# Layer-0 attention in chunks over two shared transpose banks, and context K and V in plain fp32

## The chip, the cores and the metric

The kernel runs on the eight cores of one Trainium2 chip. Each core does the same program on its own four of the 32 batches, with no traffic between cores. The metric is device time in microseconds of the slowest core. A core has TensorE (PE, products and transposes), VectorE (DVE), ScalarE (ACT), GpSimd (POOL) and SyncE (SP), which here issues nearly all loads; each engine works through its own queue in order and waits on semaphores.

## The reference

```python
x = x + _L0_xattn_ref(_layernorm(x), ctx, ctx, Wq, Wk, Wv, Wo, bo, g)     # linear attention
x = x + _L0_ffn_ref(_layernorm(x), A, B, Wr, br)                            # 8 low-rank experts, soft router
x = x + _L1_xattn_ref(_layernorm(x), ctx, Wq, Wk, Wv, Wo, q_norm_w, k_norm_w)
x = x + _L1_ffn_ref(_layernorm(x), w_q, scales)                             # 512x512, block-scaled integers
# _L0_xattn_ref, x seen as (b, c=64, n=512):
#   qh = softmax(Wq q over a head's 64 channels) * SCALE ; kh = softmax(Wk k over n) ; vh = Wv v
#   out = Wo (kh vh^T)^T qh + bo, then divided by its norm over c, times g
# _L1_xattn_ref: 32 query heads, 8 key/value heads of 128, keys and values from [context ; latents]
#   k = rms_norm(kv @ Wk), q = rms_norm(q @ Wq), softmax(q k^T / sqrt(128)) v, then @ Wo
```

Per core x is 256 rows by 512, handled as two pairs p = 0, 1 of two batches each (128 rows).

## The kernel before, in words

Layer 0: for a pair p and each of four chunks j of 128 channels, `project_k:p.j` and `project_q:p.j` make K and Q, the maximum is taken on DVE, exp on ACT (`exp_k`, `exp_q`), Q is divided by its sums (`normalise_q`, POOL). `transpose_k:p.j.b` and `transpose_q:p.j.b` (four 128x128 transposes each, b a batch) turn these round; ACT copies each out (`copy_k`, `copy_q`). `context:p.j` multiplies the turned K by the context, `mix:p` joins that with the product of Wv and Wo (`value_output`), `output:p` multiplies by Q. A transpose step turns the columns of chunk j of all four exps, so the first one of a pair waits for all four chunks. K's transposes all go through the PSUM bank `tkp`, Q's through `tqp`. Then comes a chain on few rows: `store_output`, `square`, `sum_squares`, root, `widen_norm`, first residual, `y_root`, `normalise_y`, `transpose_y`, `router_and_low`, `router_exp`, `scale_low`, `transpose_low`, `ffn_output`, second residual, `z_root`, `normalise_z`, `transpose_z`, `z_high`, `z_low`.

Layer 1: products with accuracy near fp32 are made as three products (`three_products`, high by high, high by low, low by high) of operands split in two fp32r parts: ACT writes the high part, DVE or POOL the low one. `context_project:g` makes the context's keys and values of kv group g (0 to 7) that way: the weights arrive in one of four buffers `raw_kv`, ACT's `weights:g` (L770) and DVE's `weights:g` (L1174) split them into `stage`, and the context itself is split once (`context_high`, `context_low`). `context_evacuate`, `context_root`, `context_values`, `context_scale` and `context_keys` put the result in place. The attention has 16 steps i (group i // 2, pair i % 2): `keys_values`, `queries`, `transpose_keys`, `transpose_queries`, `scores`, `transpose_probs`, `attend`, `output_project`, with the weights of a group split in quarters by `kq_high` (ACT) and `kq_low` (POOL), `wo_high` (ACT) and `wo_low` (DVE).

The order on each engine is written by hand: a list (`PE_ORDER` and so on) up to step 3, a loop for steps 4 to 13, and a second list for the end. SP waits for all projections before it loads `raw_kq`, because that tile shares memory with layer 0's tiles.

## Time and profile before

| | |
|---|---|
| median of 3 runs | 287.91 us (287.05 to 287.99) |
| profiled execution, its own time | 287.59 us |
| its span, first to last instruction, slowest core | 285.5 us |
| the other cores' spans | 281.9 to 284.9 us |
| granted clock, mean of a core | 0.994 to 1.000 |

The page shows one execution on the slowest core. Matmuls are pipelined: a row's duration runs to the modelled end of the last product, so the cost of a step in a full queue is the difference of two starts. Busy time is the union of such durations.

### The profile page before, as it was taken

The page shows a single profiled execution, that of the slowest core. Times are in us where ns is not written, and L with a number is a line of the kernel's source. Part 1 is how long each engine was busy: PE and PEld are TensorE (multiplying, and loading weights), DVE is VectorE, ACT ScalarE, POOL GpSimd, SP SyncE. Part 2 cuts the span into 40 slices and gives each one's busy share as a digit, 9 for nine tenths or more (in the row PEclk, how much of TensorE's full clock was granted, in tenths as well). Part 3 has the DMA queues.
Part 4 walks back from the last instruction along what each step waited for, and adds up shares of the span by engine and source line. Part 5 has one row for each costly group of instructions (what it writes and reads, how often), then busy time and mean ns, then how long its engine had stood idle before and what let it go on. Part 6 is the DMA issues. An engine that isn't in the chain of part 4 may idle for free.

```text
span 285.5 us, 4775 instructions; the slowest of 8 cores (281.9 to 285.5 us)
## 1 busy us (share of the span) xinstructions
PE 260.1 (91%) x1558; PEld 203.3 (71%) x1558; DVE 194.6 (68%) x358; ACT 195.2 (68%) x506; POOL 160.4 (56%) x182
## 2 busy tenths in 40 slices
PE   0697888889999799999999999999999999999895
PEld 0233335347666687998898888988898889887774
DVE  0479766886645877578778675857675767787563
ACT  2257576775777674899977878787878787777320
POOL 1100640167407754898897868776877686412830
PEclk9999899999999999999999999999999999999999
DMA  5980002008020273126451454235514520832001
GB/s 123 273 285 20 0 3 73 1 0 291 5 76 0 75 245 126 34 90 216 143 158 34 178 184 171 75 125 187 180 21 168 187 73 2 243 128 73 0 3 73
DMA packets 9529, 31.01 MB, mean 109 GB/s; under 512 B 1568, under 2 KB 1824, under 8 KB 9504
## 3 DMA queue, kind: packets, MB, share of 16 engines
q1 hardware_dynamic: 9216, 30.17, 32.0%
q10 hardware_dynamic: 288, 0.52, 0.8%
q8 instruction: 13, 0.21, 0.3%
q14 instruction: 12, 0.10, 0.1%
HBM read 30.17 MB, written 0.52 MB: 108 GB/s over the span
## 4 chain that ended last, share of the span: by engine, by line
PE 52%; ACT 4%; DVE 2%; issue 2%; POOL 2%; ACTq 0%; DVEq 0%
PE tqp L1351 5%; PE tqp L1353 5%; PE tqp L1352 5%; PE op L1351 5%; PE op L1352 5%; PE op L1353 5%; PE kp L564 5%; PE qp L576 2%; PE kp L548 2%; PE gmp L1353 2%; PE gmp L1352 2%; PE gmp L1351 2%; PE qp L1351 2%; PE qp L1353 2%; PE qp L1352 2%
## 5 line engine op out<-in xcount | busy, mean ns | idle before, releaser
L973 POOL TENSOR_TENSOR l_wkq<-raw_kq,l_wkq 128x768 fp32r<-128x768 f32 x32 | 58.8, 1845 | 11.9 <-ACT l_wkq L805 11.9
L933 POOL TENSOR_TENSOR qn<-qn,qrec 128x1024 f32<-128x1024 f32 x8 | 15.3, 1910 | 26.4 <-DVE qrec L1089 26.4
L859 ACT ACTIVATE p_exp<-kp,bias 128x128 f32<-128x128 f32 x64 | 22.8, 370 | 9.0 <-DVE bias L1240 9.0
L805 ACT ACTIVATE l_wkq<-raw_kq 128x768 fp32r<-128x768 f32 x32 | 26.9, 844 | 0.2
L1351 PE MATMUL tqp<-l_wo,oT 128*128 128x512 f32 x64 | 26.5, 415 | 0.5 <-issue 0.5
L1351 PE MATMUL op<-l_wkq,latent_t 128*128 128x512 f32 x64 | 26.5, 414 | 0.1
L1352 PE MATMUL op<-l_wkq,latent_t 128*128 128x512 f32 x64 | 25.3, 395 | 0.0
L1353 PE MATMUL tqp<-l_wo,oT 128*128 128x512 f32 x64 | 25.2, 394 | 0.0
L1353 PE MATMUL op<-l_wkq,latent_t 128*128 128x512 f32 x64 | 25.2, 394 | 0.0
L1352 PE MATMUL tqp<-l_wo,oT 128*128 128x512 f32 x64 | 24.9, 389 | 0.0
L1223 DVE TENSOR_REDUCE q_ss<-q_sq 128x4 f32<-128x512 f32 x16 | 10.9, 683 | 19.1 <-ACT q_sq L835 19.1
L998 POOL TENSOR_TENSOR p_norm<-p_exp,prec 128x512 f32<-128x512 f32 x16 | 19.8, 1238 | 7.4 <-DVE prec L1246 7.4
L363 PE MATMUL kp<-cn,l_wk 64*128 64x512 f32 x32 | 13.8, 856 | 9.4 <-DMA l_wk<-in_l_wk 6.8
L702 ACT ACTIVATE kexp<-kp,knmax 128x512 f32<-128x512 f32 x16 | 10.9, 685 | 12.3 <-DVE knmax L1069 12.1
L1351 PE MATMUL gmp<-l_wkq,latent_t 128*128 128x256 f32 x64 | 18.7, 293 | 0.0
L1069 DVE TENSOR_REDUCE knmax<-kp 128x2 f32<-128x1024 f32 x8 | 9.7, 1216 | 12.6 <-PE kp L363 12.6
L1353 PE MATMUL gmp<-l_wkq,latent_t 128*128 128x256 f32 x64 | 18.2, 285 | 0.0
L1352 PE MATMUL gmp<-l_wkq,latent_t 128*128 128x256 f32 x64 | 18.1, 283 | 0.0
L564 PEld LDWEIGHTS kp<-kT_all,l_qT 128*128 128x128 f32 x128 | 16.3, 191 | 1.6 <-issue 0.7
L564 PE MATMUL kp<-kT_all,l_qT 128*128 128x128 f32 x128 | 17.0, 276 | 0.3 <-issue 0.3
L980 POOL TENSOR_TENSOR q_r<-q_ms,consts 128x4 f32<-128x4 f32 x16 | 16.5, 1034 | 1.3
L979 POOL TENSOR_TENSOR q_ms<-q_ss,consts 128x4 f32<-128x4 f32 x16 | 7.3, 459 | 17.0 <-DVE q_ss L1223 17.0
(223 smaller groups left out, 815.4 us busy)
## 6 DMA issues: line engine op xcount, KB each, us to landing
raw_kq<-in_l_w SPq DMA_DIRECT2D x16, 768.0 KB, 4.9
raw_kv<-in_l_w SPq DMA_DIRECT2D x8, 512.0 KB, 8.3
obuf<-in_l_w SPq DMA_DIRECT2D x8, 512.0 KB, 4.9
raw_wo<-in_l_w SPq DMA_DIRECT2D x8, 512.0 KB, 3.8
raw_kq<-in_f_wq SPq DMA_DIRECT2D x3, 256.0 KB, 4.9
raw_kq<-in_f_sc SPq DMA_DIRECT2D x3, 256.0 KB, 5.6
cn<-in_ctx SPq DMA_DIRECT2D x2, 256.0 KB, 6.3
xres<-in_x SPq DMA_DIRECT2D x2, 256.0 KB, 7.2
```

The source lines that it names most:

```text
L363: nc.tensor.matmul(kp[b], wk_raw[rows(b), j * P:(j + 1) * P], cn[p][rows(b), :], start=True, stop=True).then_inc(S["k_proj"], 1)
L564: mm = nc.tensor.matmul(sp_[:, at:at + P], qT[:, b, half * P:(half + 1) * P], keys(i, b), start=True, stop=True)
L702: nc.scalar.activation(kexp[b][:, j, :], kp[b], ACT.Exp, bias=knmax[:, p, b, j:j + 1], accum_out=ksum[:, p, b, j:j + 1]).then_inc(S["k_exp ...
L805: nc.scalar.activation(kq(group, 0, q * KQ_PIECE, KQ_PIECE), raw_piece(raw_kq, q, KQ_PIECE), ACT.Copy).then_inc(S["kq_high"], 1)
L859: last = nc.scalar.activation(pe_[:, a, :], sp_[:, a * P:(a + 1) * P], ACT.Exp, bias=bias[:, a:a + 1], scale=L1_SCALE, accum_out=psum_[:, ...
L933: nc.gpsimd.tensor_tensor(heads(qn[:, :, j, :]), heads(qn[:, :, j, :]), spread(qrec[:, p, :, j, :], L0_DH), ALU.mult).then_inc(S["q_norm"], 1)
L973: nc.gpsimd.tensor_tensor(kq(group, 1, q * KQ_PIECE, KQ_PIECE), raw_piece(raw_kq, q, KQ_PIECE), plain(kq(group, 0, q * KQ_PIECE, KQ_PIECE) ...
L980: return nc.gpsimd.tensor_tensor(root[:], mean[:], consts[:, 0:n], ALU.pow)
L998: nc.gpsimd.tensor_tensor(pn[:], pe_[:], spread(prec[:], P), ALU.mult).then_inc(S["p_normed"], 1)
L1351: nc.tensor.matmul(out, stationary[0], moving[0], start=first, stop=False)
L1352: nc.tensor.matmul(out, stationary[0], moving[1], start=False, stop=False)
L1353: return nc.tensor.matmul(out, stationary[1], moving[0], start=False, stop=last)
```

## The change

It takes the 5 parts below together. (1) `context_project` multiplies plain fp32 `cT` by the raw fp32 weights, eight products for a group where there were 24; the splits of weights and context are gone, `raw_kv` has eight buffers, in the memory that `l1_wo0` and `l1_wo1` use later, and results go to bank `op` for groups 0 to 3, to the `qp` banks for 4 to 7. (2) A transpose step turns the four column blocks of chunk j alone and so waits for that chunk only; b = 0 goes through `tkp`, b = 1 through `tqp`, for K and Q alike; `context:p.j` becomes four accumulations of 128 columns for each batch, and `value_output` and `mix` write both halves of the rows. (3) PE first makes nine 128x128 fp32 products of the constant `same_batch`. (4) x is loaded ahead of the context rows, all loads of `raw_kv` and of group 0's `raw_kq` are issued at once, and layer 0's working tiles share memory with `w_kq` and later ones instead. (5) The loop of steps 4 to 13 and the end lists are written out as one list for each engine, in another order.

```diff
-    project_k:0.0 project_k:0.1 project_q:0.0 value_output project_k:0.2 project_q:0.1 project_k:0.3 project_q:0.2
...
+    project_k:0.0 project_q:0.0 value_output transpose_k:0.0.0 transpose_k:0.0.1 project_k:0.1 project_q:0.1
+    context:0.0 context_project:0 transpose_k:0.1.0 transpose_k:0.1.1 project_k:0.2 project_q:0.2 context_keys:0
+    transpose_q:0.0.0 transpose_q:0.0.1 context_project:1 transpose_k:0.2.0 transpose_k:0.2.1 project_k:0.3
...
-        chain_bank, context_banks = kp, [query_banks[0], query_banks[1], tqp]
...
+        transpose_banks, mix_banks, chain_bank = [tkp, tqp], [op0, gmp], kp
+        context_banks = [op0] * 4 + query_banks * 2
...
-                at_least(sp, S["ckv_low"], group - RAW_STAGES + 1)
-                sp.dma_start(raw_kv[group % RAW_STAGES][:], w_d[group, :, 0:KV_COLS]).then_inc(
-                    S[f"kv_in{group % RAW_STAGES}"], 16)
+                sp.dma_start(raw_kv[group][:], w_d[group, :, 0:KV_COLS]).then_inc(S[f"kv_in{group}"], 16)
...
-            sp.wait_ge(S["q_proj"], 2 * HC * HP)
-            sp.wait_ge(S["k_proj"], 2 * HC * HP)
...
+            pe.wait_ge(S["ones_ready"], 1)
+            for _ in range(WARM_PRODUCTS):
+                nc.tensor.matmul(gmp[:, 0:P], same_batch[:], same_batch[:], start=True, stop=True)
+
...
-                if j == 0:
-                    pe.wait_ge(S["q_norm"], HC * (p + 1))
-                at_least(pe, S["qt_copied"], at_pair(p, j, b))
+                pe.wait_ge(S["q_norm"], HC * p + j + 1)
+                pe.wait_ge(S["kt_copied"], min(at_pair(p, j, b) + 2, 2 * (HC * HP - 1) + b) + 1)
+                if p == HP - 1 and j == HC - 1:
+                    pe.wait_ge(S["qt_copied"], at_pair(p, j, b) - 1)
                 for c in range(HC):
-                    mm = nc.tensor.transpose(tqp[:, c * P:(c + 1) * P], qn[:, b, c, j * P:(j + 1) * P], ident[:])
+                    mm = nc.tensor.transpose(transpose_banks[b][:, c * P:(c + 1) * P],
+                                             qn[:, b, j, c * P:(c + 1) * P], ident[:])
                 mm.then_inc(S["tq_done"], 1)
...
-                if j == 0:
-                    pe.wait_ge(S["k_exp"], at_pair(p, HC - 1, b) + 1)
-                at_least(pe, S["kt_copied"], at_pair(p, j, b))
+                pe.wait_ge(S["k_exp"], at_pair(p, j, b) + 1)
+                if p == 0 and j == 1:
+                    pe.wait_ge(S["kt_copied"], b + 1)
+                at_least(pe, S["qt_copied"], at_pair(p, j, b) - 3)
                 for c in range(HC):
-                    mm = nc.tensor.transpose(tkp[:, c * P:(c + 1) * P], kexp[b][:, c, j * P:(j + 1) * P], ident[:])
+                    mm = nc.tensor.transpose(transpose_banks[b][:, c * P:(c + 1) * P],
+                                             kexp[:, b, j, c * P:(c + 1) * P], ident[:])
...
-                for b in range(2):
-                    mm = nc.tensor.matmul(gmp[rows(b), :], cT[p][:, j, (1 - b) * SEQ:(2 - b) * SEQ], kT[j % 2][b][:],
-                                          start=(j == 0), stop=(j == HC - 1))
+                for c in range(HC):
+                    for b in range(2):
+                        mm = nc.tensor.matmul(gmp[rows(b), j * P:(j + 1) * P],
+                                              cT[p][:, c, (1 - b) * SEQ:(2 - b) * SEQ],
+                                              kT[j % 2][b][:, c * P:(c + 1) * P], start=(c == 0), stop=(c == HC - 1))
...
+                    for r in range(2):
+                        for b in range(2):
+                            mm = nc.tensor.matmul(mix_banks[b][rows(r), c * SEQ:(c + 1) * SEQ],
+                                                  gsb[rows(b), c * P + r * SEQ:c * P + (r + 1) * SEQ],
+                                                  wvo[rows(b), (2 * c + r) * SEQ:(2 * c + r + 1) * SEQ],
+                                                  start=True, stop=True)
...
                 if group == 0:
+                    pe.wait_ge(S["wvo_ready"], 1)
+                if group == 1:
+                    pe.wait_ge(S["ckt_copied"], 1)
+                if group == 2:
+                    pe.wait_ge(S["o_stored"], 1)
+                if group == 3:
+                    pe.wait_ge(S["ckt_copied"], 3)
+                if group == 4:
                     pe.wait_ge(S["q_sub"], HC * HP)
-                if group == 2:
-                    pe.wait_ge(S["qt_copied"], 2 * HC * HP)
-                pe.wait_ge(S["ckv_low"], group + 1)
-                at_least(pe, S["ckt_copied"], group - 2)
...
+                if group >= 6:
+                    pe.wait_ge(S["ckt_copied"], group - 1)
+                pe.wait_ge(S[f"kv_in{group}"], 16)
                 for p in range(HP):
                     if group == 0:
...
-                        mm = three_products(nc, context_kv(group)[:, p, :],
-                                            [context_t[:, p, c, part, :] for part in range(2)],
-                                            [stage(group, part)[:, c * 256:(c + 1) * 256] for part in range(2)],
-                                            c == 0, c == HC - 1)
+                        mm = nc.tensor.matmul(context_kv(group)[:, p, :], cT[p][:, c, :],
+                                              raw_kv[group][:, c * 256:(c + 1) * 256], start=(c == 0),
+                                              stop=(c == HC - 1))
...
-            raw_kv = [sb(f"raw_kv{j}", [P, KV_COLS], FP32, early) for j in range(RAW_STAGES)]
-        w_o = [sb("l1_wo0", [P, 2, O_COLS], FP32R), w_o1]
+            raw_kv = [sb(f"raw_kv{g_}", [P, KV_COLS], FP32, early) for g_ in range(L1_KV)]
+        w_o = [sb(f"l1_wo{j}", [P, 2, O_COLS], FP32R) for j in range(2)]
```

The first place is PE in layer 0 of pair 0. Before, from project_k:0.3 (`cn,l_wk`) on (`kexp` is the exp of K, `kT` its turned copy, `cT` the turned context, `xn` the normalised x):

```order
L363 MATMUL kp<-cn,l_wk 128x512 x2
L352 MATMUL qp<-l_wq,xn 128x512 x2
L381 MATMUL tkp<-ident,kexp 128x128 x8
L363 MATMUL kp<-cn,l_wk 128x512 x2
L352 MATMUL qp<-l_wq,xn 128x512 x2
L381 MATMUL tkp<-ident,kexp 128x128 x8
...
L381 MATMUL tkp<-ident,kexp 128x128 x8
L393 MATMUL gmp<-kT,cT 64x512 x2
L381 MATMUL tkp<-ident,kexp 128x128 x8
```

Now, from the first transposes on, ahead of project_k:0.1:

```order
L409 MATMUL tkp<-ident,kexp 128x128 x4
L409 MATMUL tqp<-ident,kexp 128x128 x4
L388 MATMUL kp<-cn,l_wk 128x512 x2
L377 MATMUL qp<-l_wq,xn 128x512 x2
L423 MATMUL gmp<-kT,cT 64x128 x8
L540 MATMUL op<-raw_kv,cT 128x256 x8
...
L518 MATMUL op<-ident,context_ks 128x128 x2
L398 MATMUL tkp<-ident,qn 128x128 x4
L398 MATMUL tqp<-ident,qn 128x128 x4
L540 MATMUL op<-raw_kv,cT 128x256 x8
```

Each chunk's transposes follow its own projection, and a context_project (the `raw_kv` rows) stands in between.

The second place is PE from output:1 on (`qT,mT`), through the small steps of pair 1's chain. Before; the cuts leave out the rows of the three products of context_project:2 and :3:

```order
L422 MATMUL op<-qT,mT 64x512 x8
L1351 MATMUL tqp<-l_wo,context_t 128x256
...
L465 MATMUL kp<-ident,low 128x128
L433 MATMUL kp<-same_batch,sq 128x2 x4
L470 MATMUL kp<-ffn_out,lowT 128x512
...
L441 MATMUL kp<-ident,wide 128x128 x4
L476 MATMUL kp<-ident,normalised 128x128 x4
```

Now, from ffn_output:0 (`ffn_out,lowT`) to context_project:7:

```order
L505 MATMUL kp<-ffn_out,lowT 128x512
L457 MATMUL op<-qT,mT 64x512 x8
L518 MATMUL qp<-ident,context_ks 128x128 x2
L468 MATMUL kp<-same_batch,sq 128x2 x4
L540 MATMUL qp<-raw_kv,cT 128x256 x8
L476 MATMUL kp<-ident,wide 128x128 x4
L511 MATMUL kp<-ident,normalised 128x128 x4
L540 MATMUL qp<-raw_kv,cT 128x256 x8
L484 MATMUL kp<-ident,normalised 128x128 x4
L518 MATMUL qp<-ident,context_ks 128x128 x2
L493 MATMUL kp<-ffn_in,wide 128x136 x4
L540 MATMUL qp<-raw_kv,cT 128x256 x8
```

Context_project:2, :3 and :4 have moved ahead of output:1, and :5, :6 and :7 fill the chain.

The third place is ACT in the same chain, around router_exp:1 (`e,small<-logit`). Before (from copying y to context_evacuate and context_keys):

```order
L732 ACTIVATE normalised<-xres,yr 128x512
L739 ACTIVATE wide<-kp 128x512
L770 ACTIVATE l_wo<-raw_kv 128x1024
L744 ACTIVATE e,small<-logit,small 128x8
L789 ACTIVATE context_ks,context_ss<-qp 128x128 x2
L793 ACTIVATE v_all<-qp 64x2x128 x2
L778 ACTIVATE kT_all<-tqp,qk 128x4x64
L751 ACTIVATE lowT<-kp 128x128
```

Now:

```order
L757 ACTIVATE normalised<-xres,yr 128x512
L764 ACTIVATE wide<-kp 128x512
L788 ACTIVATE latent_t<-kp 128x4x128
L796 ACTIVATE kT_all<-qp,qk 128x4x64
L835 ACTIVATE l_wo<-obuf 128x512 x2
L807 ACTIVATE context_ks,context_ss<-qp 128x128 x2
L811 ACTIVATE v_all<-qp 64x2x128 x2
L769 ACTIVATE e,small<-logit,small 128x8
L776 ACTIVATE lowT<-kp 128x128
L823 ACTIVATE l_wkq<-raw_kq 128x768
L843 ACTIVATE k_sq,k_ss<-gmp 128x128
```

Two copies of layer 1's output weights (`l_wo<-obuf`) and one context_evacuate stand in front of router_exp:1, where a weight split of the context (`l_wo<-raw_kv`) stood.

## Rows read from the trace of the kernel before

**Rows 1.** The page, busy time, share and instructions of the engines.

```profile
PE 260.1 (91%) x1558; PEld 203.3 (71%) x1558; DVE 194.6 (68%) x358; ACT 195.2 (68%) x506; POOL 160.4 (56%) x182
```

**Rows 2.** Stretches: length, busy PE, PEld, DVE, ACT, POOL, clock, DMA.

```profile
6.80:22.00 15.20, 12.53 (x39) 5.28 (x40) 8.98 (x12) 6.19 (x17) 0.75 (x2) 1.00 0.88 271
22.00:58.00 36.00, 29.66 (x148) 12.95 (x148) 28.38 (x37) 25.22 (x48) 9.57 (x7) 0.95 0.05 16
58.00:88.50 30.50, 28.38 (x196) 18.79 (x192) 19.30 (x37) 20.19 (x41) 16.34 (x16) 1.00 0.25 87
88.50:117.60 29.10, 26.21 (x196) 23.71 (x194) 20.87 (x42) 20.72 (x54) 18.57 (x28) 1.00 0.31 109
117.60:144.20 26.60, 26.34 (x172) 22.89 (x170) 19.03 (x41) 24.02 (x77) 24.05 (x27) 1.00 0.40 130
144.20:153.80 9.60, 9.60 (x62) 8.54 (x61) 7.72 (x14) 7.43 (x21) 8.44 (x8) 1.00 0.44 137
...
22.00:27.70 5.70, 3.74 (x18) 1.44 (x16) 5.58 (x6) 4.94 (x9) 0.00 (x0) 0.98 0.01 4
27.70:31.00 3.30, 3.30 (x10) 1.35 (x8) 1.93 (x3) 0.00 (x0) 1.90 (x1) 0.52 0.00 0
```

**Rows 3.** Timeline of PE, its first products: start, duration.

```profile
6.77 2.08 PE L363 MATMUL kp<-cn,l_wk 64*128 64x512 f32 x4 [6.77 <-DMA l_wk<-in_l_wk]
```

**Rows 4.** Timeline of PE from 38 to 44 us.

```profile
38.31 1.08 PE L393 MATMUL gmp<-kT,cT 128*64 128x512 f32 x4
39.31 1.13 PE L363 MATMUL kp<-cn,l_wk 64*128 64x512 f32 x4
40.38 0.66 PE L372 MATMUL tqp<-ident,qn 128*128 128x128 f32 x4
...
43.31 0.66 PE L372 MATMUL tqp<-ident,qn 128*128 128x128 f32 x4 [0.69 <-ACT qT L669]
```

**Rows 5.** Timeline of PE, output:1 and context_project:2.

```profile
84.95 3.65 PE L422 MATMUL op<-qT,mT 128*64 128x512 f32 x16
88.53 0.38 PE L1351 MATMUL tqp<-l_wo,context_t 128*128 128x256 f32 x1
...
91.48 0.27 PE L465 MATMUL kp<-ident,low 128*128 128x128 f32 x1
```

**Rows 6.** Timeline of PE, one step of scores, plain fp32.

```profile
125.00 1.05 PE L564 MATMUL kp<-kT_all,l_qT 128*128 128x128 f32 x8
125.89 0.38 PE L483 MATMUL tqp<-ident,context_ks 128*128 128x128 f32 x2
```

**Rows 7.** Groups by line: busy, mean ns; idle before, releaser.

```profile
L675 ACT ACTIVATE kT<-tkp 128x512 f32<-128x512 f32 x16 | 9.5, 596 | 9.4 <-PE tkp L381 9.3
...
L770 ACT ACTIVATE l_wo<-raw_kv 128x1024 fp32r<-128x1024 f32 x8 | 8.4, 1051 | 0.0
...
L1174 DVE TENSOR_TENSOR l_wo<-raw_kv,l_wo 128x1024 fp32r<-128x1024 f32 x8 | 11.7, 1477 | 3.4 <-ACT l_wo L770 3.4
...
L1069 DVE TENSOR_REDUCE knmax<-kp 128x2 f32<-128x1024 f32 x8 | 9.7, 1216 | 12.6 <-PE kp L363 12.6
...
L933 POOL TENSOR_TENSOR qn<-qn,qrec 128x1024 f32<-128x1024 f32 x8 | 15.3, 1910 | 26.4 <-DVE qrec L1089 26.4
...
L939 POOL TENSOR_TENSOR context_t<-cT,context_t 128x512 fp32r<-128x512 f32 x2 | 2.5, 1269 | 12.9 <-ACT context_t L713 12.9
```

**Rows 8.** Timeline of PE, first product of keys_values:1.

```profile
117.59 0.36 PE L1351 MATMUL gmp<-l_wkq,latent_t 128*128 128x256 f32 x1
```

**Rows 9.** Everything on tile cn: its two loads, ns and landing.

```profile
L280 SPq DMA_DIRECT2D cn<-in_ctx x2: 377/484/592, 2.1 to 4.6; - x2
...
DMA to landing us min/median/max: 4.5/6.3/8.1
```

**Rows 10.** Timeline of PE, first product of mix:0 and the next step.

```profile
46.89 0.37 PE L412 MATMUL op<-l_wvo,gsb 64*128 64x128 f32 x1
...
47.98 0.66 PE L372 MATMUL tqp<-ident,qn 128*128 128x128 f32 x4
```

More of the change, by code:

```diff
@@ L38 @@
 KV_COLS = W_Q
[L40 removed]
 PIECES = 4
+WARM_PRODUCTS = 9
 LAG = 3
 ATTENTION_STEPS = L1_KV * HP
[L47 removed]
 KQ_PIECE, O_PIECE = KQ_COLS // PIECES, O_COLS // PIECES
 PE_ORDER = """
[L52 to L68 removed]
@@ new lines @@
+    transpose_k:1.0.0 transpose_k:1.0.1 project_k:1.1 project_q:1.1 mix:0 transpose_q:0.3.0 transpose_q:0.3.1
+    project_k:1.2 context:1.0 output:0 project_q:1.2 project_k:1.3 transpose_k:1.1.0 transpose_k:1.1.1
+    context_project:2 transpose_q:1.0.0 sum_squares:0 transpose_q:1.0.1 context:1.1 project_q:1.3 context_keys:2
+    transpose_k:1.2.0 transpose_k:1.2.1 widen_norm:0 context_project:3 transpose_q:1.1.0 transpose_q:1.1.1
+    context_project:4 transpose_y:0 transpose_k:1.3.0 context_keys:3 transpose_k:1.3.1 router_and_low:0 context:1.2
@@ new lines @@
+    context:1.3 transpose_q:1.2.0 transpose_q:1.2.1 transpose_low:0 mix:1 transpose_q:1.3.0 transpose_q:1.3.1
+    ffn_output:0 output:1 context_keys:4 sum_squares:1 context_project:5 widen_norm:1 transpose_z:0
+    context_project:6 transpose_y:1 context_keys:5 router_and_low:1 context_project:7 transpose_low:1 keys_values:0
+    ffn_output:1 queries:0 transpose_z:1 context_keys:6 keys_values:1 queries:1 transpose_keys:0
+    transpose_queries:0 keys_values:2 transpose_keys:1 scores:0 context_keys:7 queries:2 transpose_queries:1
@@ L244, in heads @@
             return t.rearrange("p b (h d) -> p b h d", h=L0_HEADS)
-        def stage(group, part):
-            at = group % STAGES * KV_COLS
-            return w_o[1][:, part, at:at + KV_COLS]
         def kq(g, part, first, count):
@@ L400, in value_output @@
                 for c in range(HC):
[L401 to L403 removed]
+                    for half in range(2):
+                        for r, bank in ((0, gmp), (1, op0)):
+                            last = nc.tensor.matmul(bank[rows(half), c * L0_DH:(c + 1) * L0_DH], wv_raw[rows(r), c, :],
+                                                    wo_raw[rows(r), c, :], start=True, stop=True)
                 last.then_inc(S["wvo_done"], 1)
@@ L617, in column_sums @@
                 for part in range(2):
-                    mm = nc.tensor.matmul(sums[:], ones[:], f1_w[part][:, c, :], start=(c == 0 and part == 0),
+                    mm = nc.tensor.matmul(sums, ones[:], f1_w[part][:, c, :], start=(c == 0 and part == 0),
                                           stop=(c == HC - 1 and part == 1))
@@ L646, in _ @@
             in_order(PE_ORDER, steps)
-            for i in range(RAMP, ATTENTION_STEPS - TAIL):
-                keys_values(i)
-                transpose_keys(i - 1)
-                transpose_queries(i - 1)
-                queries(i)
-                scores(i - 1)
-                transpose_probs(i - 2)
-                output_project(i - 3)
-                attend(i - 2)
-            in_order(PE_END, steps)
         @block.scalar
```

442 lines of the change are left out of this document (192 added, 250 removed).

## The prediction

> **What bounds the kernel now.** I read four views: busy shares, busy time by stretch, TensorE's timeline, and the costliest groups. The page gives PE 260.1 of 285.5 us, DVE and ACT 68% each [rows 1]. That share is an average over two different stages, which the stretches separate [rows 2]. In the steady attention loop (144.2 to 153.8, one of its ten steps) PE is busy 9.60 of 9.60 us while DVE has 7.72, ACT 7.43, POOL 8.44: products alone set that stage, and the step from 117.6 to 144.2 is already as full (26.34 of 26.60). Before 88.5 it is otherwise: PE is busy 12.53 of 15.20, 29.66 of 36.00 and 28.38 of 30.50 us, and these busy times flatter it, for two reasons. First, each wait also leaves a pipeline drain that counts as busy. Second, part of it is slow: the same four products of project_k take 2.08 us at 6.77 and 1.13 us at 39.31, so PE starts at the lower of its levels (1.2 GHz) though the clock column reads 1.00 there [rows 2 to 4]; and from 27.7 to 31.0 the column itself shows 0.52 [rows 2]. So there is slack ahead of 88.5, where the last product of layer 0's attention (output:1) starts at 84.95 and ends at 88.53 [rows 5], and almost none behind it.
>
> **PE's ledger up to the end of output:1, before.** Start to start, one step costs: project 1.07 (39.31 to 40.38), one piece of context 1.00 (38.31 to 39.31), four transposes 0.58 when not waiting, which I take from 1.34 less the wait (43.31 shows 0.69 us idle in front, for ACT's copy out of the single bank) [rows 4]; mix 1.09 (46.89 to 47.98) [rows 10]; output 3.58. Sixteen projects 17.1, 32 transpose steps 18.6, eight context 8.0, two mix 2.2, two output 7.2, value_output 1.1, small steps of the p = 0 chain about 2.8 (my estimate from the four-transposes price): 57.0. Two context_project at 2.95 (88.53 to 91.48, 24 products [rows 5]) and two context_keys add 6.4. That is 63.4 of the 81.8 us from 6.77 to 88.53: 18 us are waits and half clock.
>
> **The change part by part.**
> (1) Context K and V in plain fp32. A plain 128-column product is two instructions of 0.111 us each (125.00 to 125.89, eight of them [rows 6]), so a 256-column one is 2 x 0.22 and a step of eight 3.55 us, against 2.95 for 24 split products. PE pays +0.6 x 8 = **+4.8 us**. The Trainium skill (FP8 and Floating Point Precision, "TensorE Precision Notes") says true fp32 takes four passes through the array. The row agrees (four passes over 128 columns at 2.4 GHz are 0.213, measured 0.222 for two instructions); by four passes against three the step would go from 2.95 to 3.93, that is +7.8 instead of +4.8.
> (2) What this frees: eight ACT copies of 1.05, eight DVE subtractions of 1.48 and two POOL ones of 1.27 [rows 7]. These engines are not the bound, so I count it at nothing by itself; cover is their idle time in [rows 2]. Its worth is freedom: a group's product needs only its load and cT, so groups 0 and 1 move in front of the transposes of chunk 1 and 2, and five of eight (not two) stand ahead of output:1's end.
> (3) Chunk by chunk, two banks. transpose_k:0.j waits for one exp, not for four, and alternates tkp and tqp, so the 0.69 us behind each transpose step [rows 4] has other work in it. Cost of cutting: context is 16 instructions of 128 columns instead of four of 512; the two column halves ran side by side in the row of output (16 instructions of 512 in 3.58, one at a time they would be 16 x 0.43 = 6.8 [rows 5]) and in mix's row halves. I take no change, bounds 0 and +0.85 per piece (no side by side: 16 x 0.111 = 1.8), the rows nearest being those two. Mix and value_output double their instructions; 0 to +1 each, I take 0.3.
> (4) Nine fp32 products on a constant first. They start when same_batch is set (2.7 us) and at the slow price, 4 x 128 columns at 1.2 GHz = 0.43, end at 6.6, before weights land. The first load takes 4.5 us from issue to landing, the next up to 8.1 [rows 9]; x is now first and the context rows second, so project_k:0.0 starts near 8.8 instead of 6.77 (**+2** at the very front), but x's normalised rows, by the same landing times, are ready near 9 instead of 12.5 (my estimate). The slow price hit about five project steps before 22; at full price each saves about 0.9, so **-4.5** of PE time, of which some lies in waits anyway.
> (5) Loads: six raw_kv and group 0's raw_kq go out at once, with no wait for the projections; they share nothing with layer 0's tiles. In [rows 2] the DMA has room: 0.05 busy from 22 to 58. Hidden.
> (6) Attention order. The loop is written out and reordered; work per step is the same, and PE had no idle to give, so the gain here is nothing and the loss 0 to 4.
>
> **The sum.** I laid the new PE order against the durations above, each step starting at the later of PE free and its inputs (a maximum 1.22, a copy 0.60, normalise_q 1.91 [rows 7], the two exps of a K chunk about 1.4). x and c in: 8.8. First chunk's max ends 11.2, exp 12.6, transposes 13.4, project 0.1 to 15.6, context_project:0 from 16.7 to 20.2. From there I find no wait over 0.5 us: output:0 ends 52.6 (before 57.7), context_project:3 at 69.4, :4 at 74.2, output:1 at **87.7**. Check by ledger: 57.0 + 1.2 (transpose_low:0 and ffn_output:0 moved ahead) + 5 x 3.55 + 4 x 0.3 + 0.6 = 76.6 from 8.8 is 85.4, plus 2 us of waits in the first chunk. Real queues will add some; I take 88.7, against 88.53 before. So three more groups are done by the same time.
> From there the p = 1 chain runs to keys_values:1, which started at 117.59 [rows 8], 29.1 later. PE work between is now 21.5 (three context_project, small steps, keys_values:0, queries:0), so the chain rules: normalise, transposes, router, ffn, root. Stepwise it comes to 26.7; two wo_high pieces in front of router_exp:1 cost 1 of that. I take 27.0 (**-2.1**).
> Behind it, context_project:7 (2.95) and two context_keys (0.5) are no longer there: -3.4; with this filler gone, queries:2 and transpose_queries:3 wait for query roots, +1.5 in all: **-1.9**. What remained, 285.5 - 117.6 = 167.9, becomes 166.0.
> 88.7 + 27.0 + 166.0 = 281.7; the profiled run's time is 287.59 for a span of 285.5, so +2.1: 283.8, stated as **283.5**. The own time lies 0.3 under the median 287.91, which needs no correction.
>
> **The rivals.**
> A, slower. Context's pieces do not run side by side: each of eight costs 0.85 more, PE is full there (from 16.7 on, by my walk), output:1 ends 6.8 later: 290.3. It decides from (283.5 to 287.9) 4.4 / 8 = 0.55 us per piece on. For: 64-column weight loads between instructions; against: output's and mix's rows. 0.15.
> B, the clock. After the nine products PE waits from 6.6 to 8.8, and after each short step again; the stretch 22 to 27.7, PE busy 3.74 of 5.70, came before the fall to 0.52 in [rows 2]. If PE runs at half speed for about 6 us more than I assumed: +3, 286.5. The skill (TensorE: Matmul & The Clock Gate, "What's actually happening") says the throttled state is the default and activity releases it; with that the slow first rows agree. 0.12.
> C, more. The chunks and banks run as laid out, no fillers missed: 87.0 + 26.0 + 164.5 + 2.1 = 279.6. For: freed ACT and DVE time in the chain. 0.24.
> D, no change. The written-out attention order makes PE wait 0.3 us in each of 12 steps where the loop had none: 283.5 + 3.6 = 287.1. For: POOL has 8.44 of 9.60, so a late kq_low piece shows at once. 0.13.
> The forecast itself, 281.5 to 286: 0.36.
>
> **Numbers.** What a measurement of this kernel can tell from no change is about 0.3%, 0.9 us. Faster: 0.36 + 0.24 + 0.08 of B + 0.03 of D = 0.71; same 0.03 + 0.05 = 0.08; slower: A's 0.15, 0.01, 0.05 = 0.21. Range 278 to 290: down to C with its better half, up to A's price.
>
> **What would show it.** context_project near 3.55 us start to start; context pieces near 1.0; project_k:0.1 near 1.1; output:1 ending 87 to 90; keys_values:1 27 us later; attention steps still 9.6. I am wrong if pieces cost 1.8, if the clock column or early rows are slow beyond 12 us, if PE shows idle in front of project or transpose steps between 20 and 85, or if steady steps exceed 9.8.

## The result, and the profile after

The changed kernel takes 290.64 us (289.55 to 291.22, 4 runs) against 287.79 (287.05 to 287.99, 4 runs) for the kernel before: ratio 1.010, 95% interval 1.006 to 1.014. It is 1% slower; 283.5 was forecast, in a range of 278 to 290. In some executions the cores of a die show a lower clock and the time is 8 to 34 us longer; all times, medians and ratios here leave these out.

The profiled execution took 291.22 us. The page of its slowest core, core 2: span, busy engines, and two of the lines in 40 slices (TensorE's busy tenths, its granted clock).

```profile
span 289.1 us, 4973 instructions; the slowest of 8 cores (280.7 to 289.1 us)
PE 265.8 (92%) x1656; PEld 214.8 (74%) x1656; DVE 185.0 (64%) x346; ACT 181.4 (63%) x494; POOL 150.9 (52%) x180
...
PE   5699999999989885987999999989999999799895
...
PEclk9999999999997996899999999999999999979999
```

Against [rows 1], DVE, ACT and POOL have less to do and PE more; and the cores now lie 8.4 us apart (before 3.6), with a mean clock of 0.974 to 0.988 where it was 0.994 to 1.000. The same core by stretch, cut as in [rows 2] at the kernel's own marks: output:1 ends at 83.3, keys_values:1 starts at 113.2, keys_values:4 at 141.3, keys_values:15 at 245.7. Columns as there.

```profile
9.40:20.00 10.60, 10.55 (x79) 6.26 (x80) 6.85 (x6) 5.47 (x13) 0.00 (x0) 1.00 0.97 299
20.00:50.00 30.00, 29.86 (x237) 20.10 (x237) 25.79 (x37) 23.23 (x55) 10.05 (x10) 1.00 0.42 141
50.00:83.30 33.30, 32.98 (x251) 23.98 (x247) 21.65 (x43) 21.07 (x51) 13.48 (x19) 1.00 0.00 1
83.30:113.20 29.90, 23.15 (x115) 18.46 (x113) 13.63 (x35) 18.18 (x47) 19.28 (x26) 0.90 0.27 88
113.20:141.30 28.10, 25.11 (x144) 21.78 (x145) 13.98 (x30) 18.92 (x57) 21.80 (x22) 0.92 0.46 150
141.30:245.70 104.40, 102.59 (x628) 89.55 (x627) 75.25 (x142) 74.91 (x221) 70.48 (x73) 1.00 0.38 119
245.70:289.10 43.40, 37.38 (x196) 30.71 (x194) 26.02 (x50) 18.10 (x52) 14.27 (x21) 0.95 0.22 68
```

The change did what it is for: PE has next to no idle time from 9.4 to 83.3, and output:1 ends 5 us earlier than at 88.53 [rows 5], with three more context groups done. Then all of it is given back. From 83.3 to 113.2 PE is idle for 6.7 us and its clock is 0.90; the middle of attention, keys_values:4 to keys_values:15, takes 104.3 to 104.4 us on all cores, and in the kernel before it takes 101.3 on every core, without a wait (core 5):

```profile
144.18:245.51 101.33, 101.33 (x626) 90.23 (x624) 71.59 (x139) 79.82 (x220) 76.38 (x74) 1.00 0.39 126
```

The two stretches hold nearly the same work: the new one has one output_project and one attend more, and one queries with its two transposes less, 0.2 us in all (in a full queue output_project takes 2.85 us, attend 0.73, queries 2.87, the transposes 0.47). Of the other 2.9 us, 1.8 are waits (104.40 less 102.59); the rest I take to be busy time that waits leave behind them. The end, from keys_values:15, stretches to 43.4 on this core, where the kernel before has 40.0. What PE waits for behind 113 (us in total, times, longest):

```profile
PE kp L589 <- DVE qs L1207: 2.7, 3, 1.9
PE op L1309 <- DVE qs L1207: 1.4, 2, 1.1
PE kp L605 <- ACT kT_all L860: 1.2, 1, 1.2
PE gmp L1309 <- DVE ks L1194: 1.2, 2, 0.7
PE qp L1309 <- DVE pT L1228: 0.3, 1, 0.3
```

The same question to the kernel before (core 5, keys_values:1 to the last transpose_queries) gives no row. L589 is transpose_queries, L1309 the split products, L605 scores. The largest wait, 1.88 us, stands near the end; PE's timeline at it (start, duration), then VectorE's just ahead:

```profile
252.91 0.66 PE L589 MATMUL kp<-ident,qs 128*128 128x128 f32 x4 [1.88 <-DVE qs L1207]
...
254.59 0.63 PE L1309 MATMUL op<-l_wkq,latent_t 128*128 128x512 f32 x1
...
258.67 0.49 PE L605 MATMUL kp<-kT_all,l_qT 128*128 128x128 f32 x3
```

```profile
249.43 0.69 DVE L1267 SCALAR_TENSOR_TENSOR raw_kq<-raw_kq 128x512 f32<-128x512 int32 x1 [0.33 <-DMA raw_kq<-in_f_sc]
251.56 0.69 DVE L1267 SCALAR_TENSOR_TENSOR raw_kq<-raw_kq 128x512 f32<-128x512 int32 x1 [1.44 <-DMA raw_kq<-in_f_sc]
252.17 0.68 DVE L1207 TENSOR_TENSOR qs<-op,q_r 128x512 f32<-128x512 f32 x1
```

L1267 is f1_weight, the last layer's weights: the written-out list has f1_weight:0 and :1 ahead of scale_queries:14, the kernel before has them behind it. On this core VectorE stands 1.8 us on their load, TensorE waits for the queries behind it, and the clock falls: queries:15 takes 4.08 us (254.59 to 258.67) in place of 2.9. Only cores 2, 4 and 6 have a wait of f1_weight (1.8, 1.0, 0.4 us), and the slowest core sets the time.

A wait of the middle has the same shape without a DMA; this is read from the trace, and no run below moves it alone. VectorE before keys_values:10, which waits 0.70 us at 193.51 for ks to leave its bank:

```profile
190.04 0.69 DVE L1215 TENSOR_REDUCE nmax<-kp 128x4 f32<-128x512 f32 x1 [1.04 <-PE kp L605]
190.77 1.74 DVE L1217 TENSOR_SCALAR bias<-nmax 128x4 f32<-128x4 f32 x1
192.43 0.68 DVE L1228 TENSOR_TENSOR pT<-qp,pT 128x512 fp32r<-128x512 f32 x1
193.03 0.34 DVE L1194 TENSOR_SCALAR ks<-gmp,k_r 128x128 f32<-128x128 f32 x1
```

VectorE idles 1.04 us on PE's scores:7, and scale_keys:9, whose values were there, stands behind max_scores:7 and probs_low:6. The loop before ran scale_keys(i) right behind values_low(i), ahead of max_scores(i - 1).

### The profile page after: what moved, and what is told of

It is laid out like the page before. It is cut to its first block and busy times, and to the rows that moved or that the text cites. A ratio compares the mean times of both kernels' runs of the same rounds, so it can differ in the third digit from the quotient of the medians.

```text
span 289.1 us, 4973 instructions; the slowest of 8 cores (280.7 to 289.1 us)
## 1 busy us (share of the span) xinstructions
PE 265.8 (92%) x1656; PEld 214.8 (74%) x1656; DVE 185.0 (64%) x346; ACT 181.4 (63%) x494; POOL 150.9 (52%) x180
## 5 line engine op out<-in xcount | busy, mean ns | idle before, releaser
L993 POOL TENSOR_TENSOR p_norm<-p_exp,prec 128x512 f32<-128x512 f32 x16 | 17.8, 1113 | 23.2 <-DVE prec L1223 23.0
L1309 PE MATMUL op<-l_wkq,latent_t 128*128 128x512 f32 x64 | 27.5, 430 | 1.4 <-DVE qs L1207 1.4
L823 ACT ACTIVATE l_wkq<-raw_kq 128x768 fp32r<-128x768 f32 x32 | 26.0, 843 | 0.9 <-DMA raw_kq<-in_l_w 0.9
L1309 PE MATMUL tqp<-l_wo,oT 128*128 128x512 f32 x64 | 26.0, 406 | 0.6 <-issue 0.5
L1311 PE MATMUL op<-l_wkq,latent_t 128*128 128x512 f32 x64 | 26.0, 406 | 0.0
L1310 PE MATMUL op<-l_wkq,latent_t 128*128 128x512 f32 x64 | 25.9, 405 | 0.0
L1309 PE MATMUL gmp<-l_wkq,latent_t 128*128 128x256 f32 x64 | 19.6, 306 | 1.2 <-DVE ks L1194 1.2
L1311 PE MATMUL gmp<-l_wkq,latent_t 128*128 128x256 f32 x64 | 18.6, 291 | 0.0
L1310 PE MATMUL gmp<-l_wkq,latent_t 128*128 128x256 f32 x64 | 18.5, 290 | 0.0
L975 POOL TENSOR_TENSOR q_r<-q_ms,consts 128x4 f32<-128x4 f32 x16 | 17.5, 1097 | 1.3
L605 PE MATMUL kp<-kT_all,l_qT 128*128 128x128 f32 x128 | 17.0, 276 | 1.3 <-ACT kT_all L860 1.2
L605 PEld LDWEIGHTS kp<-kT_all,l_qT 128*128 128x128 f32 x128 | 15.9, 191 | 2.0 <-ACT kT_all L860 1.4
L1309 PEld LDWEIGHTS op<-l_wkq,latent_t 128*128 128x128 f32 x64 | 12.8, 199 | 4.8 <-DVE qs L1207 2.2
L540 PE MATMUL qp<-raw_kv,cT 128*128 128x256 f32 x64 | 16.2, 412 | 0.0
L974 POOL TENSOR_TENSOR q_ms<-q_ss,consts 128x4 f32<-128x4 f32 x16 | 4.8, 299 | 21.8 <-DVE q_ss L1200 21.8
```

Of the source, the lines that this page charges most:

```text
L540: mm = nc.tensor.matmul(context_kv(group)[:, p, :], cT[p][:, c, :], raw_kv[group][:, c * 256:(c + 1) * 256], start=(c == 0), stop=(c == HC ...
L605: mm = nc.tensor.matmul(sp_[:, at:at + P], qT[:, b, half * P:(half + 1) * P], keys(i, b), start=True, stop=True)
L823: nc.scalar.activation(kq(group, 0, q * KQ_PIECE, KQ_PIECE), raw_piece(raw_kq, q, KQ_PIECE), ACT.Copy).then_inc(S["kq_high"], 1)
L975: return nc.gpsimd.tensor_tensor(root[:], mean[:], consts[:, 0:n], ALU.pow)
L993: nc.gpsimd.tensor_tensor(pn[:], pe_[:], spread(prec[:], P), ALU.mult).then_inc(S["p_normed"], 1)
L1309: nc.tensor.matmul(out, stationary[0], moving[0], start=first, stop=False)
```

## The experiments

Each is one kernel beside runs of the kernel before on the same chip, five rounds each. Lists of steps are the ones the four engines follow.

**The old loop behind the new first steps.** On all four engines, every step that the loop and the closing lists of before hold is taken out of the written-out lists and put at their end in the old order.

```diff
-    ... queries:4 transpose_keys:3 transpose_probs:1 keys_values:4 output_project:0 attend:1 ...
+    ... | keys_values:4 transpose_keys:3 transpose_queries:3 queries:4 scores:3 transpose_probs:2 output_project:1 attend:2 ...
```

> The changed kernel up to its ramp, but with the instruction order of attention (everything from the fourth step on, on all four engines) put back to that of the kernel before. Theory (the written-out attention order is what costs: from keys_values:4 to keys_values:15 the changed kernel takes 104.3 to 104.4 us on the cores read, the kernel before 101.3): this stretch returns to 101.3 to 101.8 us, the waits for the scaled queries and for the keys' copy go, and the time is 286.5 to 287.5 us, against 290.6 for the changed kernel and 287.8 for the kernel before. Rival 1 (the plain fp32 products of the context and the half clock around 110 us take the gain): the time stays within 1 us of 290.6. Rival 2 (the order costs all of it): 284 to 285.

Measured 289.4 us, ratio 1.0057 (1.0035 to 1.0078): a miss. The pace from keys_values:4 to :15 is back at 101.1 to 101.3 us, as the theory says, but keys_values:4 starts only at 140.6 to 145.9 us: ahead of it PE waits 0.2 to 1.3 us six times (5.2 us in all between 119 and 137 on core 0). Four of the six (0.3, 0.2, 1.1 and 1.2 us) the changed kernel has too, in its first attention steps; the other two, 2.3 us, it does not have: they stand at the joint of the two orders.

**The new order behind the old ramp.** The kernel before, with the changed kernel's order from the fourth step on.

```diff
-    ... scores:2 transpose_probs:1 output_project:0 attend:1 | keys_values:4 transpose_keys:3 transpose_queries:3 ...
+    ... scores:2 transpose_probs:1 output_project:0 attend:1 | transpose_queries:3 queries:4 transpose_keys:3 keys_values:4 ...
```

> The kernel before up to its ramp, with the instruction order of attention of the changed kernel from the fourth step on. Theory (the order costs about 3 us wherever it is used): 290.5 to 292 us, against 287.8 for the kernel before, and keys_values:4 to keys_values:15 takes 104 to 105 us. Rival (the order only does badly behind the changed ramp, or costs nothing): 287.3 to 288.3.

294.9 us, ratio 1.026 (1.022 to 1.030). The order alone costs 7 us, twice my figure, on a kernel that has nothing else of the change. Its cores' clock is 0.987 to 0.999, so most of this is waits. One of them, 1.97 us ahead of keys_values:5 on core 6, belongs to the joint: the new list has output_project:0 and attend:1 between keys_values:4 and :5, here these are done before, and the changed kernel has no such wait.

**No products on constants.**

```diff
-WARM_PRODUCTS = 9
+WARM_PRODUCTS = 0
```

> The changed kernel without the nine products of constants at the start. Theory (they shift the half-clock stretch into idle time): the first project products take their double time later, output:1 ends 2 to 4 us later than at 80 to 83 us, and the time is 291.5 to 294 us against 290.6. Rival (the start is set by the loads and the softmax chain, and what is lost is made up in the waits in front of keys_values:1): output:1 moves but keys_values:1 does not, time within 0.7 us of 290.6.

There is a single time, 291.6 us, which settles little; the trace settles more (core 0, first project products):

```profile
8.17 2.08 PE L388 MATMUL kp<-cn,l_wk 64*128 64x512 f32 x4 [8.17 <-DMA cn<-in_ctx]
10.01 1.95 PE L377 MATMUL qp<-l_wq,xn 64*128 64x512 f32 x4
...
13.85 1.13 PE L388 MATMUL kp<-cn,l_wk 64*128 64x512 f32 x4
```

The changed kernel has the same two slow steps at 9.45 and 11.29 and full price at 15.62. Without the nine products output:1 ends at 81.3 to 83.7 us, with them at 80.6 to 83.3.

**Products of constants in two waits.** A step that issues n products of same_batch by itself, 128 columns each, into a bank that is free there.

```diff
-    ffn_output:1 queries:0 transpose_z:1 context_keys:6 keys_values:1
+    ffn_output:1 queries:0 fill:18 transpose_z:1 fill:14 context_keys:6 keys_values:1
```

> The changed kernel with 18 products of constants (128 columns, 0.11 us each) ahead of transpose_z:1, where TensorE waits 2.2 us, and 14 ahead of context_keys:6, where it waits 1.75 us; nothing else changed. Theory (TensorE's clock fell to half at 110 to 117 us because it had stood still there): keys_values:1 takes 1.5 us and queries:1 2.9 us in place of 2.7 and 3.5, and the time is 0.5 to 2 us under 290.6. Rival (the fall has nothing to do with the standing still): the clock column still shows 0.5 there and the time stays at 290.6 or goes up to 1 us over it.

Ratio 1.0035 (1.0010 to 1.0061), median 288.6 us: 2 us under the changed kernel, as the theory has it. On core 1:

```profile
102.66 4.18 PE L373 MATMUL tqp<-same_batch 128*128 128x128 f32 x36
106.68 0.60 PE L517 MATMUL kp<-ident,normalised 128*128 128x128 f32 x4
...
110.38 0.36 PE L1316 MATMUL gmp<-l_wkq,latent_t 128*128 128x256 f32 x1
```

A product here is two instructions (x36 for 18), 4.02 us for 18, 0.22 each and not the 0.11 I had written. The clock reads 1.00 from 70 to 130 us on this core, and keys_values:1 takes 1.51 us in place of 2.70. That the clock is what gave the 2 us is not shown: in this trace VectorE waits no more than 0.2 us for f1_weight's load on any core, where the changed kernel's slowest core lost its 1.8 us, so a part or all of the gain can be that.

**Groups 3 and 4 behind output:1.** Moved with all their parts, so that the long chain from output:1 to keys_values:1 has five groups of filler in place of three; from keys_values:1 on all engines follow the old order, as in the two runs behind this one.

```diff
-    ... context_project:3 ... context_project:4 ... output:1 context_keys:4 sum_squares:1 context_project:5 ...
+    ... output:1 context_project:3 sum_squares:1 context_project:4 widen_norm:1 transpose_z:0 context_keys:3 context_project:5 ...
```

> The changed kernel with context_project:3 and :4 moved from ahead of output:1 to behind it, the five groups 3 to 7 spread over the chain from output:1 to keys_values:1 (the last between transpose_z:1 and keys_values:1), and the order of the kernel before from there on, with two context banks from group 3 on. Theory (the changed kernel spends its filler work where TensorE had no wait, ahead of output:1, and lacks it at transpose_z:1 and behind it): output:1 ends 6 to 7 us earlier than in the changed kernel, at 73 to 76 us, keys_values:1 starts at 104 to 108 us in place of 109 to 113, no wait over 1.5 us in that chain, and the time is 280 to 285 us. Rival (the chain from output:1 is long whatever fills it, and the attention's first steps wait on VectorE and ScalarE for as long as TensorE is early): keys_values:1 may be early, but keys_values:4 starts at 140 to 143 us all the same and the time is 287 to 289.

290.1 us, ratio 1.008 (1.005 to 1.011): the theory falls. Stretches and waits of core 1:

```profile
50.00:83.30 33.30, 28.21 (x220) 19.50 (x216) 19.76 (x38) 18.43 (x39) 12.71 (x16) 0.95 0.00 0
83.30:120.50 37.20, 31.99 (x154) 26.57 (x153) 14.35 (x35) 18.88 (x53) 17.70 (x26) 0.91 0.23 72
```

```profile
PE kp L483 <- ACT normalised L754: 3.3, 2, 3.0
PE kp L510 <- ACT normalised L779: 2.0, 1, 2.0
...
PE tkp L397 <- POOL qn L931: 1.8, 1, 1.8
```

Output:1 still ends at 81.3 to 83.4: with the two groups gone PE waits 5.1 us ahead of it, for normalised queries and the p = 0 chain. Those groups cost nothing where the change put them; keys_values:1 starts at 117 to 121 us. Nor do they cover the chain: with five groups in it PE still stands idle for 5.2 us of its 37.2.

**The last of them later.**

```diff
-    transpose_z:1 context_project:7 transpose_keys:0 transpose_queries:0 context_keys:6 keys_values:1 queries:1 scores:0
+    transpose_z:1 transpose_keys:0 transpose_queries:0 context_keys:6 keys_values:1 queries:1 context_project:7 scores:0
```

> As the run with the later groups, but context_project:7 behind queries:1, ahead of scores:0, where the kernel before has it. Theory (the wait of scores:0 for the copied queries and keys is as dear as the one behind transpose_z:1): the same time within 1 us. Rival (the first attention steps need their cover): 1 to 3 us faster than with it ahead of keys_values:1.

Ratio 1.000 (0.997 to 1.002), 288.0 us: the rival is right, 2.1 us faster than with context_project:7 ahead of keys_values:1.

**The old order from keys_values:1 on, whole.** The changed kernel up to that step on PE; behind it all steps in the old order on all engines, the first four attention steps included (its context groups are done by then). On ScalarE and VectorE the old order reaches a little further forward: wo_high:0.0 and :0.1, which stood in front of router_exp:1, and wo_low:0.0 and :0.1 go behind it too.

```diff
-    keys_values:1 queries:1 transpose_keys:0 transpose_queries:0 keys_values:2 transpose_keys:1 scores:0 ...
+    keys_values:1 transpose_keys:0 transpose_queries:0 queries:1 scores:0 keys_values:2 queries:2 transpose_queries:1 ...
```

> The changed kernel up to keys_values:1, and the order of the kernel before for everything behind it (its ramp of the attention too, but with context_project:7 already done). Theory (the seam in the first hybrid made waits of 5 us, and the written-out order of the changed kernel costs 3 to 7 us): 284 to 287 us, with keys_values:4 at 139 to 142 us and 101.3 us from there to keys_values:15. Rival (the first attention steps are bound by VectorE and ScalarE, not by TensorE's work): keys_values:4 at 142 to 145 us and 288 to 290.

Its two times are 284.2 and 284.6 us (too few for an interval), 6.2 under the changed kernel. Core 3, its slowest (span 282.3): three stretches at the same marks, and PE's waits behind keys_values:1.

```profile
83.40:112.30 28.90, 23.11 (x113) 18.45 (x113) 12.77 (x33) 15.94 (x42) 18.28 (x26) 0.91 0.27 91
...
140.90:242.20 101.30, 101.30 (x625) 90.24 (x624) 67.73 (x139) 79.59 (x220) 78.66 (x74) 1.00 0.39 124
242.20:282.30 40.10, 35.72 (x195) 29.45 (x194) 26.02 (x51) 17.49 (x51) 13.94 (x21) 0.99 0.27 90
```

```profile
PE kp L604 <- ACT l_qT L867: 1.6, 1, 1.6
PE op L1308 <- DVE qs L1206: 0.6, 1, 0.6
```

Not one wait between 140.9 and 242.2. The chain ahead of keys_values:1 still has 5.8 us idle; it is 1.0 us shorter than on the changed kernel's core 2 (28.9 against 29.9), and on all cores 27.3 to 28.9 against 28.2 to 29.9, about what I had priced the two wo_high pieces at. The larger part, 5 us, lies behind keys_values:1.

**context_keys:6 behind keys_values:1.** The same kernel with one piece moved.

```diff
-    transpose_z:1 context_keys:6 keys_values:1
+    transpose_z:1 keys_values:1 context_keys:6
```

> The run with the old order from keys_values:1, with context_keys:6, which waits 1.74 us for VectorE ahead of keys_values:1, moved behind it. Theory (keys_values:1 is held by this piece for about 0.7 us beyond its own wait): 0.3 to 0.8 us under that run's 284.2 to 284.6, that is 283.5 to 284.2. Rival (the piece's wait only moves behind keys_values:1 or is hidden in scores:0's wait): 284.2 to 284.6 again.

284.3 us, ratio 0.9873 (0.9844 to 0.9903): the rival, no difference that can be seen. The wait stands ahead of keys_values:1 now, 2.73 us for ks on core 1. This and the next are the fastest versions, and the first with an interval: 1.3% under the kernel before, by which it is about 2.2% under the changed one.

**The same with filled waits.** fill:8, 7, 12, 16 and 13 ahead of context_keys:4, transpose_y:1, transpose_z:1, keys_values:1 and scores:0.

```diff
-    queries:0 transpose_z:1 keys_values:1
+    queries:0 fill:12 transpose_z:1 fill:16 keys_values:1
```

> As the run with context_keys:6 moved, with products of constants in five waits of TensorE: 8 ahead of context_keys:4, 7 ahead of transpose_y:1, 12 ahead of transpose_z:1, 16 ahead of keys_values:1, 13 ahead of scores:0 (0.11 us each). Theory (the stretch at half clock behind these waits costs 1 to 3 us and goes when TensorE doesn't stand still): the granted clock is above 0.99 from 80 to 130 us on the cores whose clock falls only there, and the time is 281.5 to 283.5 us. Rival (the clock falls all the same, or the fill delays the chain): no less than the run without it, up to 1 us more.

283.9 us, ratio 0.9857 (0.9830 to 0.9885), not to be told from the run before it. Core 3 from output:1 to keys_values:1, and from there to keys_values:4:

```profile
84.00:113.80 29.80, 29.33 (x197) 26.75 (x198) 12.93 (x33) 16.38 (x42) 19.56 (x26) 1.00 0.28 89
113.80:142.00 28.20, 27.55 (x188) 24.78 (x187) 16.04 (x34) 20.72 (x62) 20.08 (x21) 1.00 0.38 122
```

The clock is 1.00 throughout. Behind keys_values:1 that gives 2.1 us (168.1 us to the end, where core 3 of the run before it takes 170.2), but the first stretch is 0.9 us longer: at twice the price I had reckoned the fill ran past the waits.

**The new order back again, from the fifth step.** VectorE's list shows it at one place.

```diff
-    attended_low:6 values_low:9 scale_keys:9 sum_queries:9 ... max_scores:8 probs_low:7
+    ... max_scores:7 probs_low:6 scale_keys:9 reciprocal_probs:7 attended_low:5 add_output:4 sum_queries:9
```

> The run with the old order from keys_values:1 (284.2 to 284.6 us), but with the changed kernel's order for everything that its written-out list has behind the first four steps. Theory (it is the order of the steps themselves, not of the first four, that costs): 289 to 292 us, with waits of TensorE for the scaled queries, the keys' copy and the normalised weights between 130 and 215 us, as the changed kernel has. Rival (the first four steps' order was the cost): 284 to 286.

291.2 us, ratio 1.0106 (1.0075 to 1.0138): 6.8 us on top of the 284.4 of the run that it starts from (6.9 on top of 284.3), the same as on the old ramp. Core 2, the middle of attention, and the largest waits of 112 to 265:

```profile
142.00:247.00 105.00, 101.17 (x612) 88.05 (x613) 74.53 (x138) 75.17 (x219) 71.51 (x73) 1.00 0.39 122
```

```profile
PE gmp L1307 <- DVE ks L1192: 3.0, 3, 2.0
PE kp L587 <- DVE qs L1205: 2.6, 3, 1.7
```

The longest of them is again the joint, ahead of keys_values:5:

```profile
148.46 0.39 PE L1307 MATMUL gmp<-l_wkq,latent_t 128*128 128x256 f32 x1 [1.97 <-DVE ks L1192]
```

The 1.7 us is f1_weight's: VectorE waits 1.9, 1.7 and 1.9 us for its load on cores 1, 2 and 7, and these are the three slowest.

**No products on constants, on the fast version.**

```diff
-WARM_PRODUCTS = 9
+WARM_PRODUCTS = 0
```

> As the run with context_keys:6 moved, without the nine products of constants at the start. Theory (they buy nothing: without them project_k:0.0 starts at about 8.2 us all the same, bound by the load of the context, and full price is reached at 13.9 against 15.5 us): the same within 0.5 us, or up to 1 us faster. Rival (the forecast's 4.5 us of half clock that they take away): 2 to 4 us slower.

284.5 us, ratio 0.9873 (0.9842 to 0.9904), the same as with them. They buy nothing.

**f1_weight later.** The changed kernel, VectorE's list alone.

```diff
-    max_scores:13 f1_weight:0 f1_weight:1 scale_queries:14 ... scale_queries:15 reciprocal_probs:14
+    max_scores:13 scale_queries:14 ... scale_queries:15 f1_weight:0 f1_weight:1 reciprocal_probs:14
```

> The changed kernel with f1_weight:0 and f1_weight:1 on VectorE moved from ahead of scale_queries:14 to behind scale_queries:15, nothing else. Theory (on the cores where the last weights land late, here 2, 4 and 6, VectorE stands 0.4 to 1.8 us on their load with scale_queries:14 behind it, TensorE waits for that up to 1.9 us near 251 us and its clock falls behind it, which makes these cores the slowest): the slowest core is 284 to 286.5 us, the time 286.5 to 288.5 us against 290.6, and no core waits for the scaled queries near 250 us. Rival (the slow core is slow for other reasons): 289.5 to 291.

Its two times are 287.6 and 287.7 us, 3 us under the changed kernel, and the cores' spans are 280.1 to 285.5. On core 6 PE's waits of 113 to 260 are the old ones without the large one:

```profile
PE op L1309 <- DVE qs L1207: 1.5, 2, 1.1
PE kp L605 <- ACT kT_all L860: 1.2, 1, 1.2
PE kp L589 <- DVE qs L1207: 0.8, 2, 0.6
```

**f1_weight later, and filled waits.** The run above with fill:8, 7, 18, 14, 9 and 10 ahead of context_keys:4, transpose_y:1, transpose_z:1, context_keys:6, queries:3 and scores:2.

```diff
-    ... queries:3 attend:0 transpose_keys:2 transpose_queries:2 scores:2
+    ... fill:9 queries:3 attend:0 transpose_keys:2 transpose_queries:2 fill:10 scores:2
```

> As the run with f1_weight later, with products of constants in the waits of TensorE ahead of context_keys:4 (8), transpose_y:1 (7), transpose_z:1 (18), context_keys:6 (14), queries:3 (9) and scores:2 (10). Theory (the changed kernel's 6 us over the run with the old order from keys_values:1 are some 4 us of waits and 2 us of half clock): 285 to 287 us, as the waits stay, and a clock over 0.99 from 80 to 140 us. Rival (half clock is most of it): 283 to 285. Second rival (the fill gives nothing on top of the other): within 0.5 us of the run without it.

288.8 us, ratio 1.0021 (1.0003 to 1.0040): no faster than without the fill, rather 1 us slower. The clock is 0.987 to 1.000, so half clock is not what is left over the old order; and with f1_weight out of the way the fill gains nothing, which speaks for that load in the 2 us of the first filled run.

## Why the prediction was wrong

**The step that failed is (6), the attention order,** which I put at "the gain here is nothing and the loss 0 to 4" and counted at zero in the sum. With the old order from keys_values:1 on, the kernel takes 284.4 us where the changed one takes 290.6; up to 1.0 of these 6.2 us lies in the chain ahead, so the order of attention costs 5 to 6. The two runs that carry the new order alone lose 6.9 (294.9 against 288.0) and 6.8 us (291.2 against 284.4), but each has a wait of 1.97 us at its joint that the changed kernel doesn't have. With the old order the rest of the change is a gain of 1.3% (284.3 us, ratio 0.9873). I reasoned that PE had no idle time to give, so no order could gain; the same fact says that an order which leaves VectorE and ScalarE less slack can only lose, and I compared the lists for what they hold, not for what stands ahead of the instruction that a product waits for. Rival D had PE's waits from the order, at 3.6 us, but expected them of POOL's kq_low; in the changed kernel they are for VectorE's scaled queries and keys and for ScalarE's copy of the keys. My sign for it, steps over 9.8 us, was too coarse: the eleven steps went from 9.2 to 9.5 us each.

About 3 of the 6.2 us are f1_weight ahead of scale_queries:14 (290.6 to 287.6 us). The rest is mostly the middle, which all cores have: 104.4 us against 101.3. f1_weight is the part that the median core doesn't show: the medians of the dies' spans were 283.4 and 283.1 us before and are 284.0 and 283.3 now.

On core 2 the three terms of my sum came out at 83.3, 29.9 and 175.9 us where I had 88.7, 27.0 and 166.0: 5.4 too long, 2.9 and 9.9 too short. Of the 9.9, 5.9 go with the old order.

**(1) Plain fp32 context products** were right: 3.46 us start to start against 3.55 forecast, so +0.5 a group and +4.1 in all. The Trainium skill (FP8 and Floating Point Precision, "TensorE Precision Notes") gives true fp32 four passes through the array, and the row agrees: four passes over 256 columns at 2.4 GHz, eight times, are 3.41 us, an estimate from that page's count. My other figure, 3.93, scaled the split step by four thirds, but a split product takes 0.123 us (2.95 / 24), more than the 0.107 of its 256 columns at that clock. The row is here, behind two steps of transposes:

```profile
66.85 0.60 PE L398 MATMUL tkp<-ident,qn 128*128 128x128 f32 x4
67.29 0.60 PE L398 MATMUL tqp<-ident,qn 128*128 128x128 f32 x4
67.72 3.62 PE L540 MATMUL qp<-raw_kv,cT 128*128 128x256 f32 x16
71.18 0.60 PE L484 MATMUL kp<-ident,normalised 128*128 128x128 f32 x4
```

**(3) The ramp** was right in kind and too dear by 5 us. I forecast output:1's end at 87.7, taken as 88.7; it is 83.3. The mis-sized terms are the first two of the ledger. A step of four transposes costs 0.43 to 0.57, 0.48 on average, not 0.58 (66.85 to 67.29 is one of 0.44): 32 times, 3 us. A project step costs 0.96 in front of another project step and up to 1.06 elsewhere, about 1.0 and not 1.07: 16 times, 1 us. The 0.58 did not follow from its row either, as 1.34 less the wait of 0.69 is 0.65. The microsecond I added for "real queues" was not there. The check by ledger was added wrongly: its terms make 77.8 and not 76.6, so with the start and the 2 us of waits it says 88.6, further off than the walk. A context piece is 1.02 us, so rival A is out:

```profile
59.73 1.09 PE L423 MATMUL gmp<-kT,cT 128*64 128x128 f32 x16
60.75 0.70 PE L377 MATMUL qp<-l_wq,xn 64*128 64x512 f32 x2
```

**(4) The constant products** were wrong. I priced them at 4.5 us of PE time. The slow steps at the front did shrink to two, but they do so without the nine products too, and the time is the same. Why full speed comes at 13.9 to 15.6 us and in the kernel before later, I can't say; PE is busy 10.55 of 10.60 us there, before 12.53 of 15.20 [rows 2], and no run separates the two.

**The chain to keys_values:1** was forecast at 27.0 us and takes 28.2 to 29.9 on the eight cores; before, it took 28.9 to 29.0. PE waits 6.3 us in it on core 2 (0.98, 0.91, 0.47, 2.20, 1.75), and on five cores the clock is at half behind the first wait, context_project:5 taking 5.23 us in place of 3.46. Five groups of filler in place of three leave 5.2 us idle, so it is not cover that is missing; what holds normalised rows and scaled keys back there stays open, but for the 1 us of wo_high.

**The remainder** was forecast at 166.0 us and is 171.9 to 175.9. With the old order it is 170.0 on core 3 of that run, so 4 us of my error here have nothing to do with (6). They lie ahead of keys_values:4, which starts 28.6 us behind keys_values:1 where the kernel before, with 3.2 us more of context work there, has 26.6 (of the two context_keys that I took off, the second is still there). In this stretch PE is idle 2.8 us and its clock 0.91, before 0.3 us and 1.00: the first attention steps wait for scaled queries and copies, which context_project:7's 2.95 us had covered (put back there, it gained 2.1 us in the run with the last group later), and taking it away gained nothing. Rival B, the clock, played in as well: behind the waits ahead of keys_values:1 it is at half for 6.8 us (110.6 to 117.4 on core 2, 105.1 to 112.0 on core 5). That 284.3 lies beside my 283.5 is errors that cancel: on core 3 of that run my walk was 5.3 us too long before output:1 (88.7 against 83.4), 1.9 too short in the chain (27.0 against 28.9) and 4.0 too short behind it.

**(2) and (5)** held as far as a trace shows it: VectorE and ScalarE fell to 64 and 63%, and up to output:1's end the only load that PE waits for is the context rows' at the very front. What a load did to the time, the last weights', I had not looked at, as the change leaves the load alone; it moved who waits for it.

## What to carry to other kernels

When a loop is written out in another order, take every instruction that the bounding engine waits for and read what now stands ahead of it in its own queue, above all things that wait for a DMA or for the bounding engine itself; "the same work per step" says nothing. Look at the slowest core and at the spread of the cores, since a late load on one of eight is the whole kernel's time. A run that joins two orders has waits at the joint that neither order has alone: find them before its time is taken for the price of the order. Filler is worth its place only where a wait would be, and removing it from a covered place gains less than its length.
